# A stream of eight stages on one core: a respaced 32-head stage, extra TensorE products in the norm phases, a reordered 16-head causal stage

**Profiler page.** The page is one execution under the profiler, slowest core; times in us unless marked ns, Lnnn a source line. Parts: engine busy times, 40 slices in busy tenths (PEclk is TensorE's granted clock), DMA queues, the critical chain, the costliest instruction groups (busy, mean ns, idle before and its releaser), DMA issues. The chain is left out here.

```text
span 3512.5 us, 55646 instructions
## 1 busy us (share of the span) xinstructions
PE 2958.9 (84%) x21716; PEld 1853.4 (53%) x21716; DVE 2109.7 (60%) x4387; ACT 1599.9 (46%) x3123; POOL 719.0 (20%) x500
## 2 busy tenths in 40 slices
PE   8995678788789997999999979879886888876698
PEld 5663355556556664555655556556552333333465
DVE  3338877763543335555455556646645998898545
ACT  5325466653332224444344446636536666653222
POOL 3102000000000000000000015515413776774100
PEclk9775799988889998999999989999997999999699
DMA  1000000000100001000000000000002343332000
GB/s 48 1 1 3 2 2 2 2 2 1 73 25 1 1 1 51 1 1 1 1 1 1 1 26 1 1 1 1 1 1 76 132 138 121 132 138 72 1 1 12
DMA packets 22581, 94.68 MB, mean 27 GB/s; under 512 B 2288, under 2 KB 4464, under 8 KB 21552
## 3 DMA queue, kind: packets, MB, share of 16 engines
q1 hardware_dynamic: 22320, 91.12, 7.5%
HBM read 89.80 MB, written 1.31 MB: 26 GB/s over the span
## 5 line engine op out<-in xcount | busy, mean ns | idle before, releaser
L971 DVE TENSOR_REDUCE heads_halfmax<-heads_qmajor 128x1 f32<-128x512 f32 x512 | 316.1, 682 | 84.1 <-PE heads_qmajor L842 78.3
L220 POOL TENSOR_TENSOR norm_rstd<-norm_rstd,neghalf 128x4 f32<-128x4 f32 x60 | 61.1, 1018 | 1377.7 <-DVE norm_rstd L177 1377.7
L3082 DVE TENSOR_TENSOR_SCAN stream_state<-stream_decay,stream_state 128x512 f32<-128x512 f32 x256 | 308.3, 1235 | 33.5 <-ACT stream_decay L2926 33.4
L2768 PE MATMUL stream_yacc<-stream_state,ident 128*128 128x512 f32 x512 | 258.7, 634 | 0.4 <-POOL stream_state L3044 0.4
L1730 DVE TENSOR_REDUCE many_negmax<-many_score 128x1 f32<-128x1024 f32 (+7 forms) x256 | 189.6, 752 | 100.0 <-PE many_score L1608 98.4
L1416 PE MATMUL swiglu_gate_up<-HT,weights 128*128 128x512 f32 x512 | 242.5, 596 | 0.0
L1681 ACT ACTIVATE many_probsT<-many_ring 128x512 f32<-128x512 f32 x192 | 104.4, 578 | 302.0 <-PE many_ring L1616 301.7
L938 ACT ACTIVATE heads_probs<-heads_kmajor 128x1024 f32<-128x1024 f32 x184 | 185.1, 1028 | 118.8 <-PE heads_kmajor L854 117.2
L3044 POOL TENSOR_TENSOR stream_state<-XN,stream_state 128x1024 f32<-128x1024 f32 x85 | 200.5, 2361 | 102.9 <-DVE stream_state L3082 102.4
L2926 ACT ACTIVATE stream_decay<-weights,mamba_negA 128x512 f32<-128x512 f32 x256 | 170.8, 686 | 110.8 <-DVE stream_state L3082 108.3
L1692 ACT ACTIVATE many_probs<-many_score,many_negmax 128x1024 f32<-128x1024 f32 (+7 forms) x256 | 189.0, 741 | 70.5 <-DVE many_negmax L1730 70.4
(11 more groups left out here) (497 smaller groups left out, 6390.3 us busy)
## 6 DMA issues: line engine op xcount, KB each, us to landing
XN<-mamba_crows SPq DMA_DIRECT2D x85, 512.0 KB, 3.7
stream_crow<-mamba_crows SPq DMA_DIRECT2D x43, 512.0 KB, 3.6
weights<-in_w_dram SPq DMA_DIRECT2D x1, 6148.0 KB, 18.4
weights<-in_w_dram SPq DMA_DIRECT2D x1, 4274.0 KB, 13.1
weights<-in_w_dram SPq DMA_DIRECT2D x1, 3296.0 KB, 10.9
weights<-in_w_dram SPq DMA_DIRECT2D x1, 2112.0 KB, 7.5
weights<-in_w_dram SPq DMA_DIRECT2D x1, 2102.0 KB, 8.4
weights<-in_w_dram SPq DMA_DIRECT2D x1, 2048.0 KB, 8.4
```

Of the source, the lines that this page charges most:

```text
L971: nc.vector.tensor_reduce(halfmax[:, g % 2, at, h % 2:h % 2 + 1], qmajor[:, (2 * n + j) % 3, :], AX, ALU.max).then_inc(max_done, 1)
L2768: last = nc.tensor.matmul(yacc[:, half, :], m.ident[:], state[:, g % STATES, part(half)], start=(g % NS == 0), stop=(g % NS == NS - 1))
L3082: nc.vector.tensor_tensor_scan(h[:, part(half)], decay[:, (2 * g + half) % DECAYS, :], h[:, part(half)], 0.0 if half == 0 else h[:, BANK - ...
```

**Timings so far.**

- median of 3 runs (lowest to highest): 3512.82 us (3512.61 to 3522.46)
- profiled execution: its time, its span: 3514.36 us, 3512.5 us
- mean granted TensorE clock: 0.903 of full speed
- TensorE (PE) busy: 2958.9 us, 84%
- VectorE (DVE) busy: 2109.7 us, 60%
- ScalarE (ACT) busy: 1599.9 us, 46%
- GpSimd (POOL) busy: 719.0 us, 20%

**Task.**

```python
x = x + _layernorm(_L0_attn_ref(_layernorm(x, axis=-1), ...), axis=-1)   # linear attention
x = x + _layernorm(_L0_ffn_ref(_layernorm(x, axis=-1), ...), axis=-1)    # 16 heads of width 8 + experts
...
x = x + _layernorm(_L2_attn_ref(_layernorm(x, axis=-1), ...), axis=-1)   # 16 causal heads of width 64
...
# the heads stage, per batch and head (16 heads, 1024 x 1024 scores, width 8):
probs = softmax(q @ k.T / sqrt(8)); out = probs @ v
# the many stage, per batch and head (16 heads, causal, width 64):
probs = softmax(where(causal, q @ k.T / 8, -inf)); z = probs @ v; out = z @ W_O
```

**Change tried.** In the norm phases TensorE issues 14 products whose result nobody reads before it waits for the first tile, and one more behind each transpose. In the heads stage `values` is issued in four parts, one per unit; the exponentials have 10 buffers, all in an unused part of the weights' memory, where they had 7, two of them in `XN`; several events move to other units of a tile; the VectorE chain of seven small instructions becomes one reduction, and GpSimd makes the three parts. In the many stage the first two groups of transposes of unit n-2 are issued before `scores(n)`, the copies of them alternate between ScalarE and VectorE, and VectorE makes its first copy before the first maximum. The last hunk's loop runs once for each unit.

```diff
@@ norm_phase
+            def keep_busy():
+                nc.tensor.matmul(unread[:, 0, 0:P], m.ident[:], m.ident[:], start=True, stop=True)
+
             if norm:
+                for _ in range(14):
+                    keep_busy()
                 for t in range(NT):
                     wait_normalised(pe, 1, t)
                     nc.tensor.transpose(turned[:, t // 4, t % 4 * P:(t % 4 + 1) * P], m.XN[:, t, :],
                                         m.ident[:]).then_inc(turn_done, 1)
+                    keep_busy()
@@ heads: buffers and schedule
-BUFS, OWN = 7, 5
+BUFS = 10
...
-            probs_own = ph.sb("probs", [P, OWN, 1024])
-            probs_xn = m.XN[:].rearrange("p (a t) n -> p a (t n)", a=BUFS - OWN)
+            spare = s % 2 * WPART[0] + WIDTHS[s]
+            probs = m.weights[:, spare:spare + BUFS * 1024].rearrange("p (a n) -> p a n", a=BUFS)
...
-                    if h == 3 and 1 <= g <= NT:
+                    if h == 5 and 1 <= g <= NT:
                         events.append(("turn_shifted_q", g - 1))
...
-                    if n >= LAG + 5 and (n - LAG - 5) % 4 == 0 and (n - LAG - 5) // 4 < UNITS // 4:
-                        events.append(("values", (n - LAG - 5) // 4))
-                    if h == 11 and g >= 2:
+                    if LAG + 5 <= n < UNITS + LAG + 5:
+                        events.append(("values", n - LAG - 5))
+                    if h == 14 and g >= 2:
                         events.append(("turn_out", g - 2))
-                    if h == 13 and g + 1 < NT:
+                    if h == 10 and g + 1 < NT:
                         events.append(("turn_q", g + 1))
@@ heads: TensorE
-                def values(q):
-
+                def values(p):
+
+                    q, part = p // 4, p % 4
                     g, c, b = q // 4, q % 4, q // 4 // TPB
-                    pe.wait_ge(exp_done, 4 * q + 4)
-                    if c == 0:
+                    if part == 0:
+                        pe.wait_ge(exp_done, 4 * q + 4)
+                    if c == 0 and part == 0:
                         pe.wait_ge(out_free, g + 1)
-                    for kc in range(TPB):
+                    for kc in (2 * part, 2 * part + 1):
...
@@ heads: ScalarE (the copy of outp moves from h == 9 to h == 12, keep1 from 13 to 10, keep2 from 3 to 5)
...
@@ heads: VectorE
+                def lowest(g):
+                    dve.wait_ge(max_done, 32 * (g + 1))
+                    if g >= 2:
+                        dve.wait_ge(slots_done, g - 1)
+                    nc.vector.tensor_reduce(negmax[:, g % 2, :], halfmax[:, g % 2, :, :], AX, ALU.max,
+                                            negate=True).then_inc(neg_done, 1)
...
-                        if h == 11 and g >= 2:
+                        if h == 0 and g >= 1:
+                            lowest(g - 1)
+                        if h == 15 and g >= 2:
                             normalise(g - 2)
-                    dve.wait_ge(max_done, 32 * (g + 1))
-                    chain.step(nc.vector.tensor_reduce(negmax[:], halfmax[:, g % 2, :, :], AX, ALU.max))
-                    chain.step(nc.vector.tensor_scalar(negmax[:], negmax[:], -1.0, None, ALU.mult))
-                    dve.wait_ge(t1_done, g + 1)
-                    split3(nc, chain, negmax[:], qstack[:, g, :, 48], qstack[:, g, :, 49], qstack[:, g, :, 50], rest[:])
-                    dve.sem_inc(slots_done, 1)
+                lowest(NT - 1)
...
+            @block.gpsimd
+            def _(pool):
+                steps = Chain(pool, split_sem)
+                for g in range(NT):
+                    pool.wait_ge(neg_done, g + 1)
+                    pool.wait_ge(t1_done, g + 1)
+                    top = negmax[:, g % 2, :]
+                    hi, mid, lo = (qstack[:, g, :, 48 + k] for k in range(3))
+                    steps.step(nc.gpsimd.tensor_copy(hi, top))
+                    steps.step(nc.gpsimd.tensor_tensor(rest[:], top, hi, ALU.subtract))
+                    steps.step(nc.gpsimd.tensor_copy(mid, rest[:]))
+                    steps.step(nc.gpsimd.tensor_tensor(rest[:], rest[:], mid, ALU.subtract))
+                    steps.step(nc.gpsimd.tensor_copy(lo, rest[:]))
+                    pool.sem_inc(slots_done, 1)
@@ many: schedule
+            f = fills(n - 2) if 2 <= n < N + 2 else 0
+            for k in range(min(f, 2)):
+                fill("turn", (n - 2, k), ("act", "dve")[k % 2])
             if n < N:
                 step.append(("scores", n, None, None, None))
-            if 2 <= n < N + 2:
-                f = fills(n - 2)
-                for k in range(f):
-                    fill("turn", (n - 2, k), "act" if k < (f + 1) // 2 else "dve")
+            for k in range(2, f):
+                fill("turn", (n - 2, k), ("act", "dve")[k % 2])
@@ many: VectorE
-                if n < N:
-                    maximum(n, 0)
                 for idx, k in turns[:1]:
                     turned(*idx, k)
                 if n < N:
-                    maximum(n, 1)
+                    maximum(n, 0)
                 for idx, k in turns[1:]:
                     turned(*idx, k)
+                if n < N:
+                    maximum(n, 1)
```

More of the change, by code:

```diff
@@ L143, in norm_phase @@
         turned = ph.ps("turned", 4)
+        unread = ph.ps("unread", 1)
         stat_done, aggr_done, var_done, rstd_done, shift_done, norm_done, own_done = (
@@ L763, in small_head_attention @@
             halfmax = ph.sb("halfmax", [P, 2, 16, 2])
-            negmax = ph.sb("negmax", [P, 16])
+            negmax = ph.sb("negmax", [P, 2, 16])
             rest = ph.sb("rest", [P, 16])
-            probs_own = ph.sb("probs", [P, OWN, 1024])
-            probs_xn = m.XN[:].rearrange("p (a t) n -> p a (t n)", a=BUFS - OWN)
+            spare = s % 2 * WPART[0] + WIDTHS[s]
+            probs = m.weights[:, spare:spare + BUFS * 1024].rearrange("p (a n) -> p a n", a=BUFS)
             rsum = ph.sb("rsum", [P, 2, 16])
@@ L776, in small_head_attention @@
                 ph.sem(x) for x in ("logits_done", "exp_in", "exp_out", "gates_done"))
+            neg_done, split_sem = ph.sem("neg_done"), ph.sem("split")
             (t1_done, t1_kept, s_done, max_done, slots_done, t2_done, t2_kept, st_done, exp_done, pv_done, head_done,
@@ L814, in probs_of @@
             def probs_of(k):
-                return probs_own[:, k % BUFS, :] if k % BUFS < OWN else probs_xn[:, k % BUFS - OWN, :]
+                return probs[:, k % BUFS, :]
             def turned(e):
@@ L871, in values @@
                                                     stop=(kc == TPB - 1), skip_group_check=True)
-                    last.then_inc(pv_done, 1)
+                    if part == 3:
+                        last.then_inc(pv_done, 1)
                 def turn_out(e, g):
@@ L929, in _ @@
                     g, h = n // 16, n % 16
-                    if h == 3 and 1 <= g <= NT:
+                    if h == 5 and 1 <= g <= NT:
                         keep2(g - 1)
+                    if h == 12 and g >= 2:
+                        act.wait_ge(pv_done, 4 * (g - 1))
+                        if g >= 3:
+                            act.wait_ge(t3_done, g - 2)
+                        nc.scalar.activation(outT[:], outp[:, 0, :], ACT.Copy).then_inc(out_free, 1)
                     if LAG <= n < UNITS + LAG:
```

**Estimate beforehand.** VectorE's floor near 330 us, with TensorE's 332 us plus waits close to it, was taken to bound the heads stage. Sum: 3513 - 55 (heads) - 20 (many) - 10 (norm phases) = 3428 us, range 3380 to 3480 us.

**Outcome.** The edit saved 2.9% of the run time.

The changed kernel takes 3413.09 us (median of 4 runs, 3408.49 to 3415.71) against 3512.72 us, a ratio of 0.9709 (95% interval 0.9689 to 0.9730): 99.6 us less.

What follows compares the result with a forecast made beforehand.

Steps and rivals of the forecast that it cites:

- The pace of the heads stage is VectorE's, and the scores are late by their place in the order: Heads stage: VectorE's 512 maxima, 316 us busy, idle 84 us, 78 waiting for scores issued behind four units' value products.
- the gain of 55 us: Heads stage: spreading the value products and moving the chain to GpSimd shortens 430 us to about 375.
- 332 us plus its waits: Heads stage: TensorE's busy time plus waits comes close to VectorE's floor near 330 us.
- The chain that GpSimd took over: Heads stage: most of VectorE's 27 us of other work; moving it to GpSimd counted at 15 us.
- The many stage: Many stage: part of TensorE's idle 63 us of 678 us can go, counted at 20 us.
- My picture of what goes: Many stage: scores between the first two transposes and the third hide TensorE's wait for a ring slot's copying out.
- The 23 us that I read for one line: Many stage: TensorE's wait on one line alone for a ring slot to be copied out, read as 23 us.
- The norm phases: Norm phases: extra products bring TensorE's clock back from 0.50 a few us earlier, about 10 us in all.
- the multiplication by eight phases: Norm phases: a gain of 1 to 2 us taken for each of eight phases, about 10 us in all.
- The strongest way to end slower: Many stage maxima about 1 us later, late GpSimd chain: end near 3560 us; slower by over 0.3% given 0.05.

**Why the prediction was right, and where its sizes were off.**

**The main cause.** The kernel got 99.6 us faster chiefly because TensorE's products with the values in the heads stage no longer come in one burst for four units (a unit is a pair of heads, half of the keys and 128 queries), but unit by unit. With that burst alone put back the kernel took 3505.5 us instead of 3413.1, and VectorE's idle time before the 512 maxima rose from 33 to 112 us; in the kernel before it was 84. The clock alone did not do it: with the burst it was 0.97 in the later part of the heads stage, against 0.90 before and 1.00 after, and the stage was as slow as before (432.3 against 429.0 us from first to last maximum).

TensorE issues in program order, so the next scores stand behind the burst. From one unit's scores to the next ready ones are, in the trace with the burst, 0.22 us to the products that make the transposed scores, 0.32 for these, 1.86 for the four units' products with the values and 0.39 until the next scores are ready, 2.8 us, while the three score banks hold three maxima of 0.61 us for VectorE, 1.8 us. With bursts of half that length the same sum is 1.9 us, and the kernel took 3423.4 us, 10 more instead of 92. So the cost is not a price per product: it grows fast once the stretch is longer than what the buffers hold. The sum does not give the whole size. For the full burst it makes 1.0 us, and the trace shows gaps of 1.10 to 3.00, on average 1.8 us (85.3 us at 48 bursts); for the half burst it makes under 0.1, and the trace shows 0.22 to 0.57, on average 0.35 us (27.4 us at 79 bursts). The 10 us of the half burst are net of two waits of TensorE that the changed kernel has (11.6 and 7.9 us) and this one has not.

Not all of the 92 us can be booked on the burst of the kernel before, as the events moved within a tile are still in their new places in this test and the maxima wait 28 us longer than before. With VectorE's chain of seven small instructions put back as well, taking the burst away is worth 3516.4 - 3445.9 = 70 us.

The Trainium skill, "TensorE: Matmul & The Clock Gate", Part 2, step 1, says that weight loads may be pulled ahead but "The MATMULs themselves stay in program order"; the trace agrees, the scores start at 569.39 us, as the burst that began at 567.53 us ends. The Trainium skill, "Perfetto Trace Analysis", Optimization Strategy, says that a gap that keeps coming back on the engine that should be saturated can mean too little buffer room; here most of the gap went with three score banks as before, by shorter bursts (112 to 33 us).

What idle time is left has its places too: 0.75 us once a tile behind TensorE's wait of 0.89 us for ScalarE's copy of a tile's result, and 0.34 to 0.38 us behind each group of transposes, where the stretch from scores to the next ready ones is 2.0 us.

**The pace of the heads stage is VectorE's, and the scores are late by their place in the order: right.** The step that was mis-sized is the gain of 55 us. The stage's maxima went from 429.0 to 352.7 us, 76 us. I had kept a reserve for TensorE, "332 us plus its waits", as if its busy time were a floor near 375 us. It was not one: the changed stage took 354 us with TensorE busy 312. The busy time recorded before was in part that of a lower clock: one product with the values took 0.310 us on average at a clock of 0.90 and 0.274 us at 1.00.

**The total is nearer than its terms.** Between the norm phases' marks the heads stage gained 82 us where 55 were counted, the many stage 20 where 20 were counted, and all else together lost 1 us where the norm phases were to gain 10. That the sum came within 15 us of the measured time is in part luck: the misses have opposite signs.

**The chain that GpSimd took over: counted at 15 of the 55 us, worth 33.** With VectorE making the three parts of the maxima itself again, in seven small instructions at each tile's end, the kernel took 3445.9 us. The stage grew by 40 us: the chain's own length is 24, and another 16 us of waits come with it. But a price for a part alone depends on the other. With the burst in place too the kernel took 3516.4 us, only 11 more than with the burst alone, and in the traces the stage grew by 4 us: VectorE's idle time before the maxima was 95.5 us instead of 112.1, so most of the chain fell into time in which VectorE stood idle anyway. Splitting the gain into two fixed shares is therefore a wrong picture. Starting from the kernel with both, the burst gone alone gives 70 us, the chain gone alone 11, and both 103 (44, 4 and 84 us in the stage of the traces, of which that with both is the fastest of its runs). The third part, ten buffers and moved events, gave nothing alone: with burst and chain both put back the kernel took 3516.4 us.

**The many stage: counted at 20 us, measured at 11 to 18.** With the scores of the 16-head causal stage issued ahead of all the transposes again the kernel took 3425.9 us, 13 us more (11 by the ratios to the kernel before), and in the trace the stage lost 18 us (657 to 675). My picture of what goes was half right: most waits for the copies of the turned probabilities went (58.5 to 11.5 us in the longest lines), but the transposes now wait 28.5 us for slots that the values and the projections filled. The 23 us that I read for one line were those of weight loads, which overlap with the matmuls; the transposes themselves waited 15.8 us there.

**The norm phases: counted at 10 us, measured at 2 to 4, not clear of the spread.** Without the extra products the kernel took 3417.1 us, with overlapping intervals. They did what was expected of the clock: in the first 20 us of the fourth norm phase it was 0.82 and 0.84 with them and 0.51 and 0.50 without, and the first eight projections behind it took 3.87 us with them and 5.56 without (6.23 in the kernel before). The norm phase itself kept its length (17.3 us from GpSimd's first instruction to the next stage's first product in all three kernels), and the many stage that follows took the same with and without them (707.4 and 707.5 us). The step that failed is the multiplication by eight phases: three stages gained 2.9, 2.5 and 2.0 us, and the others gained nothing that shows. The Trainium skill, "TensorE: Matmul & The Clock Gate", Part 1, says that the throttled clock is the default and that activity releases it; the clock of 0.50 after TensorE had stood nearly idle agrees.

**The strongest way to end slower did not come.** It was that later maxima in the many stage and a late GpSimd chain eat the gain. VectorE is busy 369 of 657 us in the many stage and had room. GpSimd's five steps end 1.6 us after VectorE's reduction (507.0 to 508.6 us), and the transpose that needs them came at 511.3 us.

**What to carry to other kernels.**

When an engine sets the pace and another feeds it in program order, compare the longest stretch of other work between two feeds with what the buffers hold: 2.8 us against 1.8 us left a gap of 1.8 us at each burst here, and 1.9 against 1.8 us one of 0.35. Pieces of one unit stand 1.6 us from scores to the next ready ones (1.19 us to the next issue, 0.39 until ready), and between such units VectorE did not wait. Two delays that fall into the same waits must be removed together, and their gains must not be added from tests of one alone. A higher clock of TensorE is not yet time: extra products in eight norm phases raised it from 0.50 to 0.84 in one of them and brought 2 to 4 us.

**What the runs showed of the hardware.**

- The small chain of 1.7 us a tile came with a lower granted clock: 0.93 in the heads stage with it and 1.00 without. The kernel with bursts ran at 0.97 and was 60 us slower than the one with the chain, so the clock by itself does not rank these kernels.
- GpSimd makes the three parts about a quarter slower than VectorE for 128 x 16 elements (0.23 to 0.26 us a step against 0.18 to 0.21 us); its power function on 128 x 4 elements takes 1.02 us.
- The two kernels with the burst put back scatter widely, 3487.9 to 3537.1 us in ten runs and 3481.5 to 3524.4 in eleven, where the kernel with only the chain put back stays within 3444.8 to 3447.3 us in four. It is not the burst by itself: the kernel before has it too and stays within 3506.9 to 3522.7 us in nineteen runs. The longer runs show the lower mean clock (3537.1 us at 0.909, 3487.9 at 0.925). The linear-attention stage, which no kernel here changes beyond the norm phase ahead of it, ended between 253 and 272 us in the profiled executions. Why was not looked into.
